# Causal attention: score and mask products as four products of 32 array columns each

**Profile.** How to read it: one execution, slowest core, us unless ns; L and a number is a source line. 1 busy time by engine, 2 the same in 40 slices (tenths; PEclk the granted TensorE clock), 3 DMA queues, 4 the chain that set the end, 5 groups by cost and what they waited for, 6 DMA issues and landing times. The chain is left out here.

```text
span 6529.1 us, 101602 instructions
## 1 busy us (share of the span) xinstructions
PE 5865.2 (90%) x29700; PEld 2741.1 (42%) x29700; DVE 4215.3 (65%) x6934; ACT 2697.6 (41%) x5424; POOL 1252.0 (19%) x681
## 2 busy tenths in 40 slices
PE   7699999999997886999999999979897989678889
PEld 3223333333333552233333333336554555466655
DVE  5688787877862236887878878622345632798832
ACT  1046666666673221566666666732221111000011
POOL 1598700000000112000000000001131100577710
PEclk9789999999998997899999999989998999777799
DMA  6412200000002123000000000021101110000011
GB/s 182 123 57 79 67 19 30 17 30 21 27 4 89 55 83 122 23 23 29 18 30 17 30 24 24 4 82 50 48 10 54 39 47 29 27 20 19 20 37 32
DMA packets 216345, 283.99 MB, mean 43 GB/s; under 512 B 17186, under 2 KB 188196, under 8 KB 207140
## 3 DMA queue, kind: packets, MB, share of 16 engines
q1 hardware_dynamic: 198180, 246.14, 12.1%
q0 software_dynamic: 4064, 25.18, 1.1%
q10 hardware_dynamic: 13600, 6.56, 0.3%
HBM read 183.19 MB, written 94.11 MB: 42 GB/s over the span
## 5 line engine op out<-in xcount | busy, mean ns | idle before, releaser
L351 DVE TENSOR_REDUCE a_piece_max<-a_first_ps 128x1 f32<-128x512 f32 (+3 forms) x4608 | 2676.2, 640 | 643.5 <-PE a_first_ps L244 397.5
L323 ACT ACTIVATE a_exps<-a_second_ps 128x512 f32<-128x512 f32 (+3 forms) x4608 | 2243.0, 566 | 1306.1 <-PE a_second_ps L257 809.1
L241 PE MATMUL a_first_ps<-a_k_rows,a_q_rows 96*128 96x512 bf16 (+3 forms) x4608 | 1730.7, 379 | 129.9 <-DMA a_v_cols<-v_cols 98.3
L257 PE MATMUL a_second_ps<-a_q_rows,a_k_rows 98*128 98x512 bf16 (+3 forms) x4608 | 1557.6, 365 | 41.1 <-ACT a_exps L323 27.5
L270 PE MATMUL a_acc_ps<-a_exps,a_v_cols 128*32 128x512 f32 (+3 forms) x9216 | 1213.6, 572 | 0.0
L241 PEld LDWEIGHTS a_first_ps<-a_k_rows,a_q_rows 96*128 96x128 bf16 x4608 | 449.7, 98 | 1410.7 <-DVE a_piece_max L351 1060.4
L257 PEld LDWEIGHTS a_second_ps<-a_q_rows,a_k_rows 98*128 98x128 bf16 x4608 | 444.5, 98 | 589.0 <-ACT a_exps L323 332.0
L888 POOL MEMSET m_spread<- 16x256 f32 x2 | 0.6, 302 | 3038.0 <-POOLq L1960 3038.0
L1034 PE MATMUL f_up_ps<-f_xt,f_wi 128*128 128x512 f32 x896 | 406.7, 597 | 9.8 <-DMA f_bias_out<-in_L_ffn_down_bias_dram 9.8
L1045 PE MATMUL f_y_ps<-f_wd,f_act_t 128*128 128x256 f32 x1792 | 392.1, 379 | 0.0
L1045 PEld LDWEIGHTS f_y_ps<-f_wd,f_act_t 128*128 128x128 f32 x1792 | 338.3, 190 | 46.5 <-issue 1.9
(11 more groups left out here) (216 smaller groups left out, 5322.0 us busy)
## 6 DMA issues: line engine op xcount, KB each, us to landing
v_cols<-p_v_tiles SPq DMA_DIRECT2D x16, 1024.0 KB, 7.1
a_v_cols<-v_cols SPq DMA_DIRECT2D x32, 512.0 KB
f_raw<-x SPq DMA_DIRECT2D x32, 512.0 KB, 4.5
q_parts<-p_parts SPq DMA_DIRECT2D x32, 384.0 KB, 2.7
k_parts<-p_parts SPq DMA_DIRECT2D x32, 384.0 KB, 2.8
a_q_rows<-q_parts SPq DMA_DIRECT2D x32, 384.0 KB
a_k_rows<-k_parts SPq DMA_DIRECT2D x32, 384.0 KB
x<-f_y SPq DMA_DIRECT2D x24, 512.0 KB, 3.2
```

The source lines that it names most:

```text
L241: done = pe.matmul(first_ps[:, j % FS, 0:width], q_rows[0:ROWS, h.slot, qt * P:(qt + 1) * P], k_rows[0:ROWS, h.slot, k0:k0 + width], start ...
L257: done = pe.matmul(second_ps[:, slot, start:BANK], k_rows[0:ROWS + 2, h.slot, kt * P:(kt + 1) * P], q_rows[0:ROWS + 2, h.slot, q0 + start: ...
L323: nc.scalar.activation(exps[:, t % NE, start:BANK], second_ps[:, t % NS, start:BANK], ACT.Exp, scale=HD ** -0.5).then_inc(exp_ready, 1)
L351: nc.vector.reduce_max(piece_max[:, qt, piece:piece + 1], first_ps[:, j % FS, 0:width], AX.X).then_inc(first_read, 1)
```

**Starting point.**

| | before |
|---|---|
| time, median of 3 runs | 6530.19 us |
| the three runs | 6528.11, 6530.19, 6543.3 us |
| span of the profiled execution | 6529.1 us |
| TensorE busy over the span | 5865.2 us (90%) |
| VectorE busy | 4215.3 us (65%) |
| ScalarE busy | 2697.6 us (41%) |
| matmuls in the span | 29700 |
| first score products (4608) busy | 1730.7 us |
| second score products (4608) busy | 1557.6 us |
| value products (9216 records) busy | 1213.6 us |
| mask products, first and second (1024 each) busy | 234.4 and 216.3 us |

**Task.**

```python
scores = jnp.einsum('bhqd,bhkd->bhqk', Q, K) / jnp.sqrt(jnp.float32(d_k))
causal = jnp.tril(jnp.ones((S, S), dtype=bool))
scores = jnp.where(causal, scores, -jnp.inf)
attn = jax.nn.softmax(scores, axis=-1)
out = jnp.einsum('bhqk,bhkd->bhqd', attn, V)
```

**Modification.** A helper issues a product as four, each on 32 columns of the stationary operand and on 32 partitions of the output, with the same moving operand and with its place in the array given. The score and mask products of both passes go through it; value products and the transpose of the maxima are as they were. The semaphore is incremented by the last of the four.

```diff
+            def by_quarters(out, left, right, start, stop):
+
+                for c in range(0, P, 32):
+                    done = pe.matmul(out[c:c + 32], left[:, c:c + 32], right, start=start, stop=stop, tile_position=(0, c))
+                return done
+
             def first_job(h, j):
 
                 qt, k0, width, diagonal, _ = jobs[j]
                 pe.wait_ge(first_read, h.past(J, max(0, j - FS + 1)))
-                done = pe.matmul(first_ps[:, j % FS, 0:width], q_rows[0:ROWS, h.slot, qt * P:(qt + 1) * P],
-                                 k_rows[0:ROWS, h.slot, k0:k0 + width], start=True, stop=diagonal is None)
+                done = by_quarters(first_ps[:, j % FS, 0:width], q_rows[0:ROWS, h.slot, qt * P:(qt + 1) * P],
+                                   k_rows[0:ROWS, h.slot, k0:k0 + width], start=True, stop=diagonal is None)
                 if diagonal is not None:
-                    done = pe.matmul(first_ps[:, j % FS, diagonal:diagonal + P], ident_bf[:, :], mask_first[:, :],
-                                     start=False, stop=True)
+                    done = by_quarters(first_ps[:, j % FS, diagonal:diagonal + P], ident_bf[:, :], mask_first[:, :],
+                                       start=False, stop=True)
                 done.then_inc(first_ready, 1)
...
-                done = pe.matmul(second_ps[:, slot, start:BANK], k_rows[0:ROWS + 2, h.slot, kt * P:(kt + 1) * P],
-                                 q_rows[0:ROWS + 2, h.slot, q0 + start:q0 + BANK], start=True, stop=not masked)
+                done = by_quarters(second_ps[:, slot, start:BANK], k_rows[0:ROWS + 2, h.slot, kt * P:(kt + 1) * P],
+                                   q_rows[0:ROWS + 2, h.slot, q0 + start:q0 + BANK], start=True, stop=not masked)
                 if masked:
-                    done = pe.matmul(second_ps[:, slot, start:start + P], ident_bf[:, :], mask_second[:, :],
-                                     start=False, stop=True)
+                    done = by_quarters(second_ps[:, slot, start:start + P], ident_bf[:, :], mask_second[:, :],
+                                       start=False, stop=True)
                 done.then_inc(second_ready, 1)
```

**Estimate beforehand.** TensorE was taken to bound the kernel where the change acts; 1080 overlapped rounds x 0.23 us gave 248 us at most, less some 50 us, so 6530 - 200 = 6330 us, with a range of 6240 to 6800.

**Effect.** New time over old: 0.9698, so faster.

| | before | after |
|---|---|---|
| time, median | 6535.2 us (4 runs) | 6338.65 us (4 runs, 6334.48 to 6346.07) |
| ratio | | 0.9698, 95% interval 0.9684 to 0.9712 |
| span of the profiled execution | 6529.1 us | 6337.9 us |

The kernel is 3.0% faster: 197 us by the medians, 191 us by the two profiled spans. The main cause: TensorE lost some 0.24 us in each of the 36 rounds of a head, because the array changed between products on all of it and value products on strips of 32 columns, and with every product of the loop but one in strips these changes are gone.

A forecast was written before the change was run, and what follows sets the result against it.

The forecast's parts named there:

- The main cause of the 197 us: Switches between strips and whole array cost 0.09 us entering, 0.14 leaving value products; removing them wins 248 us at most.
- What bounds it: Where the change acts, TensorE sets the time: busy 394 of 400 us, VectorE 327, ScalarE 273.
- That four strips stream side by side without loss: Columns streamed stay as they are: eight f32 value records, alone some 3.4 us, move the next product by only 0.99.
- The rival: Instruction issue: a 0.055 us floor makes a mask in strips 0.22 us, 6790 us in all; chance of slower 0.38.
- The sum: Some 1080 overlapped rounds x 0.23 = 248 us at most, some 50 us off: 6530 - 200 = 6330 us.
- short products and masks: In the score passes, one part of the some 50 us taken off the gain.
- rounds that wait for ScalarE or VectorE: Rounds where ScalarE or VectorE ends the wait instead of TensorE; another part of the some 50 us taken off.

**Why the prediction was right, and where its sum was off.**

**The main cause of the 197 us, right.** The array loses time (0.24 us in a round, that is, for each set of four value products) when it changes between products on all 128 columns and the value products on strips of 32, and issuing the other products in strips as well removes these changes. The prediction read 0.09 us going in and 0.14 coming out from the kernel before. With all products in strips a score product moves the value products by 0.22 us instead of 0.31, and they move the next by 0.86 instead of 0.99. With strips only behind the value products, so that there were as many changes as before at other places, a pair of changes took 0.24 us as before (0.097 + 0.030 + 0.116), 20 of the 36 rounds of a head were unchanged to 0.005 us and the kernel took 6492.6 us, 40 us less than before; about half of the 40 fits changes that now fall into waits, and the other half stays open. With strips only in the first pass, 232 changes in a head instead of 72, it took 6991 us. With two strips of 64 columns it took 6580 us and both gaps were back, so the cost belongs to any change of the width. At each of these changes the weights of the next product are loaded only with it (0.002 to 0.004 us ahead, where it is often 0.22 us inside a run of one kind).

It is the division of the array that counts and not the columns in use. The transpose of the maxima uses 32 columns, as a strip does, but is issued without a place in the array. Between whole products it stood without a gap (0.005 us beyond streaming going in, 0.001 coming out, medians over 32 transposes of the kernel before); between strips it loses 0.13 us going in and 0.11 coming out. TensorE around one of them after the change:

```profile
1248.64 0.30 PE L240 MATMUL a_second_ps<-mask_second,ident_bf 128*32 128x128 bf16 x4
1248.91 0.29 PE L256 MATMUL a_first_ps<-ident,a_neg_max 128*32 128x128 f32 x1
1249.13 0.35 PE L240 MATMUL a_second_ps<-a_q_rows,a_k_rows 98*32 98x384 bf16 x4
```

It starts 0.27 us behind the mask, where 0.06 was enough before, and holds the next product for 0.22 us instead of 0.11.

The Trainium skill, TensorEngine Tiling (Array Packing), section Key Properties, states that changing the tiling mode, not just the tile, drains TensorE; its section Tiling Modes lists four tiles of 32 columns, two of 64 and the whole array as different modes. This case's traces agree that a change costs time, and they price it at 0.2 to 0.24 us for a change and the change back.

**What bounds it, right.** TensorE was forecast to set the time of causal attention. It is busy 394 of 400 us there before and after, and what it lost in gaps came out of the kernel's time.

**That four strips stream side by side without loss, right.** It was read from f32 value products and held for bf16 scores: 0.22 us for 512 columns either way. The Trainium skill, TensorEngine Tiling (Array Packing), section Key Properties, says that tiles operate independently; one strip started a score product 0.2 us ahead of a value product on another (1306.44 and 1306.65 us), which agrees.

**The rival, wrong.** The prediction gave a chance of 0.38 to a slower kernel, with the issue of instructions as the strongest way to it: 0.055 us as the least distance of two matmuls on one another's heels, so 0.22 us for a mask in strips and 6790 us in all. A mask in strips moves its successor by 0.05 to 0.06 us with four loads and four matmuls. The 0.055 us was no floor of issue; it is what 128 columns take to stream (0.053 us at 2.4 GHz), and the prediction should have seen that, as the four value strips started within 0.02 us of each other in the trace of before. That rival was given too much weight in the chances.

**The sum, 200 us forecast and 197 measured, right in total and wrong in its parts.** The prediction took 0.23 us in each of the 1080 rounds in which two heads overlap (30 heads of 36 rounds), 248 us, and some 50 us off. Measured, such a round gave 0.175 us on average, 189.5 us in all, 58 less than the 248. The prediction put its 50 us on short products and masks, which cost nothing, and on rounds that wait for ScalarE or VectorE, where only a part went. The shortfall by rounds:

- The three rounds at each head's end that wait for exponentials (32 to 34) saved 0.10 to 0.15 us, 10 us in all under the assumed 0.23.
- Round 35 lost 6 us instead of winning 7. In every third head the loop turns there, and in the second attention these four turns took 7.5 to 8.3 us instead of 6.1 to 6.5; the prediction had no term for that.
- Six rounds near each head's start (0.03 to 0.16 us) are another 21 us short. In each of them at least one score product starts within 0.07 us of the end of the VectorE reduction or the exponential that frees its PSUM bank, in three of them (rounds 0, 5 and 9) already in the kernel before. That points to waits for VectorE and ScalarE, but rounds that saved in full show the sign too, so it isn't settled.
- Round 31 is 2 us short in spite of the transpose, which adds its two gaps there, some 7 us in 30 heads. The last 12 us are spread over the other rounds.

The last head of each attention, which has no first pass beside it and was left out of the sum, gave 8.2 us. That makes 198 us in causal attention; the spans differ by 191, since the rest of the kernel took some 6 us more. So the way was right, and that the total came within 3 us was luck in part.

**What to carry to other kernels.**

When products on the whole array and products on strips of it alternate, compare start distances at the border with distances inside a run of one kind: here a pair of borders cost 0.24 us, and no view of busy time showed it. Issuing the wide products in strips of the same width removed it at no cost in streaming. Half measures didn't: two strips of 64 columns lost the whole gain, strips only behind the value products kept 0.6% of the 3.0%, and strips in one pass alone made the kernel 7% slower. Where a change of width can't be avoided, a place next to a wait that is there anyway was cheaper here: with the masks whole, a pair of changes cost 0.10 us in the rounds that wait and 0.17 in the others.

**What the runs showed of the hardware that was not expected.**

- Two strips of 64 columns are no middle way: between 64 and 32 columns the array takes the same 0.10 us in and 0.14 us out as between 128 and 32.
- Strips get out of step, by 0.42 us in this stretch: one strip has started a score product before the other three have. Records of a strip ahead then stand in the timeline before those of a product issued earlier.

```profile
1303.60 1.03 PE L276 MATMUL a_acc_ps<-a_exps,a_v_cols 128*32 128x512 f32 x8
1304.04 0.38 PE L240 MATMUL a_first_ps<-a_k_rows,a_q_rows 96*32 96x512 bf16 x1
...
1304.46 0.39 PE L240 MATMUL a_first_ps<-a_k_rows,a_q_rows 96*32 96x512 bf16 x3
```

- The strip ahead is the one that carries the semaphore, as the last issued of the four. Still the semaphore counted only at 1304.88 us, 0.04 us after the modelled end of the other three, and VectorE's reduction started at 1304.90 (read from the trace). In this stretch the one semaphore of four strips stood for all of them.
- The turn of the loop over three heads got longer in some kernels. The idle time of TensorE put down to issue in the second attention was 16.6 us before, 24.3 us with all products in strips (29700 matmuls became 63492, and the instruction queue moved 8.37 MB instead of 4.01), 30.1 us with the masks whole and 26.1 us with two strips of 64 columns, both of which have fewer instructions than the kernel after. So their number alone doesn't explain it, and the cause stays open.
